# A four-layer kernel on one core: first-layer products with stationary values, probabilities normalised ahead of their turn, norm factors turned from their column, and one routing for all batches

**Profile.** How to read it: one execution, slowest core, us unless ns; L and a number is a source line. 1 busy time by engine, 2 the same in 40 slices (tenths; PEclk the granted TensorE clock), 3 DMA queues, 4 the chain that set the end, 5 groups by cost and what they waited for, 6 DMA issues and landing times.

```text
span 1448.0 us, 23894 instructions
## 1 busy us (share of the span) xinstructions
PE 1291.5 (89%) x9334; PEld 791.3 (55%) x9334; DVE 913.3 (63%) x1975; ACT 664.0 (46%) x1424; POOL 302.3 (21%) x309
## 2 busy tenths in 40 slices
PE   6878697997997888779899979999799989899998
PEld 4456565876674666445666757755344323224555
DVE  4478753343354568865687657677578868775366
ACT  2345042762651322016443535566466646576621
POOL 1242072000102510474001201044421312101000
PEclk8988698998998879759999989999999989999999
DMA  8000023332100220123523463321330121200000
GB/s 247 21 1 1 1 85 120 89 106 70 29 8 18 57 39 4 62 66 71 144 85 99 123 163 105 121 69 30 66 74 4 33 39 34 36 1 29 1 8 22
DMA packets 65101, 86.23 MB, mean 60 GB/s; under 512 B 9566, under 2 KB 49374, under 8 KB 63326
## 3 DMA queue, kind: packets, MB, share of 16 engines
q1 hardware_dynamic: 60892, 76.30, 20.1%
q0 software_dynamic: 4096, 8.40, 2.0%
HBM read 62.19 MB, written 22.48 MB: 58 GB/s over the span
## 4 chain that ended last, share of the span: by engine, by line
PE 63%; DVE 13%; DMA 9%; POOL 5%; issue 4%; ACT 3%; SPq 3%; DVEq 0%; ACTq 0%; POOLq 0%
PE psB L420 29%; PE psA L420 27%; PE psB L424 5%; DMA wA<-slots_x 3%; DVE mx L1478 2%; POOL slots_x L1945 2%; DMA arena<-scr1k 2%; PE psA L424 2%; DMA arena<-scr2k 2%; DVE st L1177 1%; ACT pbuf L1807 1%; ACT pbuf L1725 1%; DMA arena<-slots_x 1%; SPq L2049 1%; DMA scr1k<-arena 1%
## 5 line engine op out<-in xcount | busy, mean ns | idle before, releaser
L1807 ACT ACTIVATE pbuf<-psA 128x512 f32<-128x512 f32 (+3 forms) x768 | 350.6, 489 | 249.0 <-PE psA L420 241.1
L1478 DVE TENSOR_REDUCE mx<-psA 128x1 f32<-128x512 f32 (+3 forms) x520 | 326.0, 660 | 83.5 <-PE psA L420 80.7
L420 PE MATMUL psA<-arena 64*64 64x128 f32 (+6 forms) x1504 | 187.9, 291 | 2.2 <-ACT pbuf L1807 1.4
L420 PEld LDWEIGHTS psA<-arena 64*64 64x64 f32 (+3 forms) x1504 | 111.1, 135 | 70.4 <-ACT pbuf L1807 30.6
L1725 ACT ACTIVATE pbuf<-psA,st,rq 128x128 f32<-128x128 f32 x256 | 92.7, 467 | 99.9 <-DVE st L1181 99.9
L420 PE MATMUL psA<-arena,w 96*128 96x512 bf16 (+4 forms) x320 | 112.7, 404 | 6.1 <-DMA arena<-scr2k 3.3
L420 PE MATMUL psA<-w_mdiagT,w_identb 128*128 128x128 bf16 x512 | 108.8, 222 | 0.0
L420 PE MATMUL psB<-pbuf,arena 128*5 128x512 f32 (+3 forms) x1024 | 93.4, 438 | 0.5 <-ACT pbuf L1807 0.4
L420 PE MATMUL psB<-xf,wA 128*128 128x128 f32 x624 | 93.0, 294 | 0.0
L1904 POOL TENSOR_TENSOR sm<-sm,w_ohalf 128x4 f32<-128x4 f32 x24 | 24.5, 1030 | 294.7 <-DVE sm L1048 294.7
L420 PEld LDWEIGHTS psB<-xf,wA 128*128 128x128 f32 x624 | 81.5, 203 | 7.6 <-issue 2.4
(11 more groups left out here) (318 smaller groups left out, 2325.5 us busy)
## 6 DMA issues: line engine op xcount, KB each, us to landing
wA<-in_moe SPq DMA_DIRECT2D x39, 576.0 KB, 3.8
wA<-in_moe SPq DMA_DIRECT2D x39, 256.0 KB, 3.1
slots_x<-wA SPq DMA_DIRECT2D x20, 256.0 KB, 3.7
slots_y<-tH SPq DMA_DIRECT2D x18, 256.0 KB, 3.7
wA<-slots_x SPq DMA_DIRECT2D x15, 256.0 KB, 4.0
arena<-scr2k SPq DMA_DIRECT2D x48, 64.0 KB
scr1q<-arena SPq DMA_DIRECT2D x4, 384.0 KB, 3.9
scr1k<-arena SPq DMA_DIRECT2D x4, 384.0 KB, 4.2
```

The costliest lines, as they stand in the source:

```text
L420: return pe.matmul(out, lhsT, rhs, start=start, stop=stop, skip_group_check=True)
L1478: dv.tensor_reduce(m[:, t, h:h + c], maxb(lay, b, n)("mx", lay, b, n)[:, 0:c * k].rearrange("p (c k) -> p c k", c=c), AX.X, ALU.max) \
L1807: ac.activation(pb(lay, b, s, j)[:, 0:T - q0_], scoreb("ex", lay, b, s, j)[:, 0:T - q0_], ACT.Exp, bias=0.0, scale=1.0) \
```

**Old kernel.**

- time, median of 3 runs (lowest, highest): 1451.62 us (1449.86, 1457.27)
- the profiled execution: 1449.79 us, of which the span of its instructions is 1448.0 us
- TensorE, weight loads: 1291.5 us busy (89%), 791.3 us (55%)
- VectorE: 913.3 us (63%)
- ScalarE: 664.0 us (46%)
- GpSimd: 302.3 us (21%)
- mean granted TensorE clock: 0.926

**Task.**

```python
q = rmsnorm((xn @ wq.T).reshape(B, T, 16, 64)); k = rmsnorm((xn @ wk.T).reshape(B, T, 4, 64)); v = ...
mask = (i >= j) & (i - j < 64)                      # window of 64 tokens
attn = softmax(where(mask, q k^T / 8, -inf))
y = (attn @ v).reshape(B, T, 16 * 64) @ wo.T        # layer 0, attention
...
probs = softmax(x @ router_w.T)                     # layers 0 and 1: 8 experts
top_w, top_idx = top_k(probs, 2)                    # a token goes to two of them
```

**Change tried.** Four edits and a new list:

1. `yv` takes both halves at once: the values (64 columns) are stationary, the turned probabilities move (`ps[:, :, k, r]`, 2 halves of 64 columns), the products of chunks go to partitions 0-63 and 64-127 by turns and come out turned already. `yt` has no transposes left; the copy on ScalarE stays. The column of ones is gone.
2. The sum of the probabilities comes from the accumulator output of each exponential (`accum_out`); a new step `nz` on VectorE inverts it and multiplies the 128x512 probabilities ahead of their transposes, which now wait for it.
3. `ln3` and `kn0` give TensorE the column itself, with step 0, instead of a widened copy.
4. `rt` only copies the logits; a new step `rts` does softmax, ranks and choice for all four batches at once. Ranks are kept in bfloat16.
5. `MERGE` is another list.

```diff
 def ln3(tag, b):                                    # TensorE
-    pe.wait_ge(*ln_wide.at(tag, b))
-    v, bank = tA("wide", tag, b).rearrange("p (t r) -> p t r", t=4), misc(*u)
-    tr4(bank, lambda t: v[:, t, :]).then_inc(*ln_turned.up(tag, b))
+    pe.wait_ge(*ln_pow.at(tag, b))
+    st, bank = small("ln", tag, b), misc(*u)
+    tr4(bank, lambda t: st[:, 4 + t:5 + t].to_broadcast([P, P])).then_inc(*ln_turned.up(tag, b))
...
-def yv(b, i, x):                                    # TensorE
-    for k in range(4):
-        m = mm(bank[:, 65 * k:65 * k + 65], ps[:, k, :], vwin[b % 2][:, 4 * h + k, kv, :], True, True)
-def yt(b, i):
-    for k in range(4):
-        m = tr(accO(*u)[:, P * k:P * k + P], y[:, k, :, :].rearrange("p x d -> p (x d)"))
+def yv(b, i):
+    for k in range(4):
+        for hf in range(2):
+            r = slice(64 * hf, 64 * hf + 64)
+            m = mm(bank[r, :, k, :], vwin[b % 2][:, 4 * h + k, kv, :], ps[:, :, k, r], True, True)
...
-def yv(b, i, x):                                    # VectorE
-    dv.reciprocal(rcp(*u), y4[:, :, 64]).then_inc(*y_rc.up(*u))
-    dv.tensor_tensor(ysb(b, i)[:, :, x, :], y4[:, :, 0:64], rcp(*u).unsqueeze(2).to_broadcast([P, 4, 64]), ALU.mult)
+def nz(b, i, x):
+    dv.wait_ge(*s_exp.at(*u))
+    dv.reciprocal(rcp(*u), st2(b, i)[:, 4 * x:4 * x + 4]).then_inc(*s_rc.up(*u))
+    dv.wait_ge(*s_rc.at(*u))
+    dv.tensor_tensor(Sm(*u), Sm(*u), rcp(*u).unsqueeze(2).to_broadcast([P, 4, P]), ALU.mult).then_inc(*s_n.up(*u))
...
+def rts(lay):                                       # VectorE
+    dv.wait_ge(*rt_in_sb.at(lay, 3))
+    softmax(lg, small("sx", lay), 16, (lay,))
+    dv.tensor_tensor(rk, pj, pe_, ALU.is_equal).then_inc(*vstep.up())
+    dv.tensor_tensor(rk2, pj, pe_, ALU.is_gt).then_inc(*vstep.up())
+    dv.tensor_tensor(rk, rk, W["tril8"][:, 0:8, :].unsqueeze(1).to_broadcast([P, 16, 8, 8]), ALU.mult)
+    dv.tensor_tensor(rk, rk, rk2, ALU.add).then_inc(*vstep.up())
+    dv.tensor_reduce(r3, rk, AX.X, ALU.add).then_inc(*vstep.up())
+    dv.tensor_scalar(top_m[:, 0], r3, 0.5, None, ALU.is_lt)
+    dv.tensor_scalar(top_m[:, 1], r3, 1.0, None, ALU.is_equal).then_inc(*vstep.up())
...
 # ScalarE, sc
-    a = ac.activation(sm[:, k, :], S[:, x, P * k:P * k + P], ACT.Exp, bias=..., scale=...)
+    a = ac.activation(sm[:, k, :], S[:, x, P * k:P * k + P], ACT.Exp, bias=..., scale=..., accum_out=st[:, 4 * x + k:4 * x + k + 1])
...
 MERGE = (
-    "13al3cl2clclcl2clc2lclcl2c2l2cl4cl3clcl2clc2lclcl2clb3cj2cj2cbjcjc2jb4c4j3cjcbc2jc2jcb2c2jcj2cb2c2j2"
+    "12acal2clcl2clc2l2c2l2c2l2cl2cl2cl5c2l3cl3c6l2cb2cj4cjbjc2jcjcjc3jbcjcjc2j3cj2cbcjc2jcb4cj2c2j2c2j3c"
```

More of the change, by code:

```diff
@@ L33 @@
[L33 to L37, removed]
@@ L657, in dsp @@
                 pe.wait_ge(*tabs_in.at())
-                for b in range(NB):
-                    pe.wait_ge(*rt_out.at(lay, b))
+                pe.wait_ge(*rt_out.at(lay))
                 bank, ob = misc(*u), W["onesb"][:, :]
@@ L1156, in kn0 @@
             def kn0(b, kv):
-                st, bank = smq("ks", b), nr(b)("kn", b, kv)
-                for w in tQ.free("kn", b, kv):
-                    dv.wait_ge(*w)
-                dv.wait_ge(*ks_pow.at(b))
-                dv.tensor_copy(tQ("kn", b, kv).rearrange("p (t r) -> p t r", t=4),
-                               st[:, 16 + 4 * kv:20 + 4 * kv].unsqueeze(2).to_broadcast([P, 4, P])).then_inc(*kn_wide.up(b, kv))
-                if kv == 3:
-                    smq.give(("ks", b), kn_wide.now())
+                bank = nr(b)("kn", b, kv)
                 dv.wait_ge(*kn_turned.at(b, kv))
@@ L1210, in wo0, with softmax @@
                 xadd.value["wo", b, h] = xadd.s.n
-            def rt(lay, b):
+            def softmax(lg, sx, n, key):
+                m, t, r = (sx[:, k * n:k * n + n] for k in range(3))
+                dv.tensor_reduce(m, lg, AX.X, ALU.max).then_inc(*vstep.up())
+                dv.wait_ge(*vstep.now())
+                dv.tensor_tensor(lg, lg, m.unsqueeze(2).to_broadcast([P, n, 8]), ALU.subtract).then_inc(*rt_log.up(*key))
+                dv.wait_ge(*rt_exp.at(*key))
+                dv.tensor_reduce(t, lg, AX.X, ALU.add).then_inc(*vstep.up())
+                dv.wait_ge(*vstep.now())
+                dv.reciprocal(r, t).then_inc(*vstep.up())
+                dv.wait_ge(*vstep.now())
+                dv.tensor_tensor(lg, lg, r.unsqueeze(2).to_broadcast([P, n, 8]), ALU.mult).then_inc(*vstep.up())
@@ L2145, in streams @@
             for lay in (0, 1):
-                ffn += [("rt", lay, b) for b in four] + [("dsp", lay)] + [("xt", lay, b) for b in four]
+                ffn += [("rt", lay, b) for b in four] + [("rts", lay), ("dsp", lay)] + [("xt", lay, b) for b in four]
                 ffn += moe(lay) + [("cmb", lay, b) for b in four]
@@ L2305, in layout @@
     f["wv0"] = T_(x["L0_attn_wv"])
-    heads = np.array([[[4 * kv, 4 * kv + 2], [4 * kv + 3, 4 * kv + 1]] for kv in range(4)]).reshape(8, 2)
+    heads = np.array([[[4 * kv, 4 * kv + 3], [4 * kv + 2, 4 * kv + 1]] for kv in range(4)]).reshape(8, 2)
     f["wo0"] = np.ascontiguousarray(np.asarray(x["L0_attn_wo"]).T.reshape(16, 64, P)[heads].reshape(8, P, P).transpose(1, 0, 2))
```

265 lines of the change are left out of this document (116 added, 149 removed).

**Effect.** Change in run time: -3.4%.

| | before | changed |
|---|---|---|
| median of the runs | 1450.82 us (1449.86 to 1457.27, 4 runs) | 1400.33 us (1398.28 to 1410.97, 4 runs) |
| profiled execution, span | 1449.79, 1448.0 us | 1402.13, 1400.3 us |

The ratio is 0.9658, 95% interval 0.9600 to 0.9715: faster by 50 us, where I had forecast 34 (1417 us, range 1389 to 1440).

A forecast was written before the change was run, and what follows sets the result against it. TensorE was taken to bound the kernel overall, with the attention loop and VectorE limiting parts of the first 40%. Terms by stretch summed to -34 us, 1449.8 to 1416 us; forecast 1417 us for the median, range 1389 to 1440.

The forecast's parts named there:

- The accumulator: ScalarE's exponentials: the accumulator output adds 0.11 us to each, 0.9 us for each attention step.
- the loop: Attention steps: scores, maxima and exponentials in turn through three engines, growing from 7.04 to 7.9 us.
- the product: New product on TensorE in each attention step: 16 records in 0.95 us, before 2.18; 32 steps save 39 us.
- The rival of the separate ScalarE instruction: Attention loop: accumulator at 0.35 us for each exponential makes the loop 9.8 us, kernel slower at 1457 us; chance 0.08.
- the upper half of the bounds: Accumulator cost for each exponential, bounds 0 and 0.35 us: upper half nearer if it makes two instructions on ScalarE too.
- Halves side by side: New product on TensorE: both column halves run together, saving 39 us; one after the other would save 16 us.
- Norm factors from their column: Norms without widened copies: 5 us less for the four ahead of layer 0's routing, 3 us for all twelve later ones.
- Joint routing: Routing of four batches at once: layer 0 in 9.2 us, 10.5 us less; layer 1's all behind the last batch.
- Normalising ahead ... which hides it: VectorE's wider multiplication ahead of the transposes: 17 us more, hidden because VectorE is busy for only part of the steps.
- The saving turns into idle: Rival, 1436 us: loop, scatters and loads set layer 0, only norms and routing tell, -15.5 us; chance 0.17.
- The order: New list: +4 us at batch 0's end; 8 us of projection and sums and a 4.5 us experts' block move into steps.
- a rival that loses, 1451 us: From 632 us on: the new list raises TensorE's idle time from 50 to 84 us, the gain is gone; chance 0.10.

The follow-up runs named there:

- halves_in_turn: The changed kernel with all eight records of the new product's first column half ahead of the eight of the second: 1406.0 us.
- norm_route: The kernel before, with old list and products, plus only the norm factors from their column and the joint routing: 1439.4 us.
- route_apart: The changed kernel in its own list, with layers 0 and 1 routed batch by batch as before: 1423.6 us.
- no_norm_old_list: The changed kernel's edits in the old list as in old_list_norm_first, but without sums and normalisation (probabilities not normalised): 1437.7 us.
- no_norm: The changed kernel in its own new list without sums and normalisation, so the probabilities are not normalised: 1387.5 us.
- the two mixed lists: Changed kernel, cut at layer 1's first exponential: new list then old order, 1415.4 us; order of old_list_norm_first then new list, 1485.1 us.
- old_list_norm_first: The changed kernel's edits in the places of the old list, both normalisations of a step ahead of the next step's maxima: 1497.9 us.

**Why the prediction was right in sign and short in size.**

**The prices of single operations held.** The accumulator costs 0.08 us for 0.11, the loop 7.70 for 7.9, the product 1.02 for 0.95, the routing 8.5 for 9.2, and TensorE's busy time is 1245 for "near 1250". The rival of the separate ScalarE instruction is half true: the instruction is there, at 209 ns, but it overlaps. The Trainium skill's rule that an accumulator output makes two instructions of one ("VectorE: DVE Perf Modes", Two Vector instructions with no wait between them) is shown here for ScalarE as well; my inference from it, that the upper half of the bounds would be nearer, was wrong. Halves side by side, my first choice, is shown by halves_in_turn.

**"Norm factors from their column": mis-sized.** I priced the four norms ahead of the routing (-5) and three us for the rest. The norms ahead of the first maxima, with the same copy, transposes and multiplication, gave 9 to 12 us (norm_route, changed kernel), and TensorE's waits there before, 8.7 us for widened factors, were to be read in the trace. My stretches of the earlier trace rows began at 145 us, so I never looked at them.

**"Joint routing": right in layer 0; in layer 1 it hangs on the list.** With the norms in front of it, for which I had 5 us more, layer 0's interval gave 11.1 us in the old list and 11.8 in the new one, for 15.5. For layer 1 I had half of 14 us as a gain in batch 3's steps and 4.3 as a loss behind them. In the old list norm_route shows -1.2 and +3.0 there, so the loss had the right sign and the gain was put too high. In the new list all four batches' routings stand behind the last maxima; "routing 9.2 for 4.9" compares the last one alone, and by route_apart a routing batch by batch costs 13 us more in that place.

**"Normalising ahead ... which hides it": wrong as an argument, right by the list.** I covered 17 us of VectorE with its idle share. The share says nothing of the place: in the old list TensorE waits for it eight times in batch 0 (26.4 us), and sums and normalisation cost 49 to 60 us, in the new list 13. I named "1 us later for each half", but not what is queued ahead of it on VectorE, the 3.35 us reciprocal.

**"The saving turns into idle": a rival that is true in the old list.** No_norm_old_list has the new products and is no faster than norm_route, which has none of them. In the middle part TensorE is busy for 445.3 us for 469.0, and the part takes 554.9 us for 554.2: the 24 us saved are all idle time there. The granted clock is 0.84 for 0.86 in it. The medians are 1437.7 and 1439.4. Busy time saved on TensorE isn't by itself time saved. Halves_in_turn says the same from the other side.

**"The order": the term that I had least.** I gave the list only the moved steps that I could name, and both the tails' gains and the steps' losses came out larger than that. What it moved into batch 0's steps I didn't count at all: 69.0 us for the first five intervals in no_norm, 57.9 in no_norm_old_list, 53.9 before. For what comes from layer 1 on I had only a rival that loses, 1451 us, and -3 in the sum. Measured is -13 in the rest of this pair; the order of those layers is worth 7 to 15 us by the two mixed lists. One sum is wrong in itself: TensorE -10 and VectorE -16.5, both half exposed, make -13 at 474 to 571 us, and I wrote -10.

That the sum came as near as 14 us was luck in part, because errors offset each other: early norms 12 too little, the part from layer 1 on 10 too little, the middle 8 too much. The last part is not explained beyond its size and TensorE's idle time; which edge of the order does it was not tried. How the 50 us split between edits and list has no answer either: each without the other is a loss or next to nothing, but for the norm and routing edits, which carry 13 to 15 us alone.

**What to carry to other kernels.**

What an operation between two engines costs can't be read from its engine's idle share: the same normalisation cost 49 to 60 us in one order and 13 in another. What counted here was what is queued ahead of it there and what the waiting engine has to do meanwhile. Look both up in the order before pricing it. When edits come with a new order of work, try edits in the old order and the order with the old work; if both lose, they are one change, and a sum over its parts can't be trusted. Before merging work of several batches, look at where each batch's turn stands: turns that an order has spread out are not all saved at the end of the chain (layer 1 in norm_route), and turns that all stand there are (route_apart).

**What the runs showed of the hardware.**

- An accumulator output on ScalarE is an instruction of its own (209 ns), of which 0.08 us shows in the pace of exponentials over 128 columns: 0.35 us before, 0.435 to 0.44 after.
- Two column halves of TensorE with all 128 rows, 16 records of 128 columns, took 1.02 us with the halves in alternation and 1.51 us one half after the other, to the next start, switches of tile shape included. The Trainium skill ("TensorEngine Tiling (Array Packing)", Tiling Modes) has a drain at each such switch. No run here separates it: the 1.02 us are 0.07 over the 0.95 that is an estimate from the records of the earlier trace rows.
- On VectorE the addition of two bfloat16 tiles of 1,024 columns takes 0.69 us, the multiplication of such a tile by a table that is both float32 and broadcast 1.23 us, as long as the comparisons of float32. Which of the two makes it slower was not tried.
- In the run in which TensorE waited more in batch 0, its granted clock there was lower too. The windows, first of norm_route, then of old_list_norm_first (columns as above; the granted clock is the number ahead of the last two):

```profile
73.00:127.00 54.00, 42.41 (x293) 30.56 (x296) 44.82 (x66) 26.35 (x62) 16.71 (x14) 0.84 0.00 1
```

```profile
73.00:145.00 72.00, 44.07 (x291) 28.90 (x292) 49.24 (x71) 30.29 (x102) 18.16 (x14) 0.74 0.00 1
```

12 of 54 us idle go with a mean clock of 0.84, 28 of 72 with 0.74, a mean of stretches at 1.2 and at 2.4 GHz; about as many records take 1.7 us more busy time. Over the whole span the two have 0.930 and 0.900.
